# A normalize, shift and blur kernel: GpSimd waits for the last ten stores and clears its record of DMAs

## The chip, the cores and the metric

The kernel runs on one core of one Trainium2 chip. The metric is the device time of one launch in microseconds. A core has the engines TensorE (PE), VectorE (DVE), ScalarE (ACT), GpSimd (POOL) and SyncE (SP), each with its own program, and 16 DMA engines that they share. Engines and DMAs tell each other of finished work by semaphores; a DMA raises its semaphore by 16 when it has landed.

## The reference

The input x is float32 of 32 images, 384 channels, 64 by 64. Each image's channels are normalized in 32 groups of 12 channels (mean and variance over the group's channels and all positions). The 384 channels form 48 positions of 8 channels each. Each position has an offset near a multiple of 16 in both axes: its channels are shifted by the rounded offset, with zeros where nothing comes in, and then blurred by a 3 by 3 kernel that follows from the offset's fraction. The result is added to x.

```
g   = (x - mean_group(x)) / sqrt(var_group(x) + 1e-5)
d   = shift(g, round(offset))              # per position of 8 channels, zeros outside
k   = exp(-((j + fx)^2 + (i + fy)^2) / (2 * 0.5^2)), normalized to sum 1, fx, fy = offset - round(offset)
out = x + conv3x3(d, k)                    # one kernel per channel
```

## The kernel before

A tile holds 128 rows (16 images of one position, 8 channels) of 4096 floats, 16 KB for each partition; two chunks of images by 48 positions make 96 tiles (ALL). Ten tiles stand in SBUF at a time (SLOTS). Three tiles make a unit, in which whole groups of channels come together.

GpSimd moves the tiles: for each there is one indirect DMA that gathers its rows of x (load, L187) and one that scatters its rows into out (store, L192), each of 2 MB. It first issues ten loads. Then, for each tile n in turn, it waits for VectorE's last column tap of n (semaphore col_taps), issues the store of n, waits until the store of tile n - 1 has landed, and issues the load that takes that slot. Every slot has a semaphore for its loads (loaded0 to loaded9) and one for its stores (stored0 to stored9), twenty in all, allocated one after the other. Behind the store of tile 86 (counted from 0) the last load is issued, and from then on there are stores alone.

ScalarE sums the values and the squares of each tile (VectorE does it for two tiles of the first unit). TensorE adds the sums over a group's channels with mask matmuls. VectorE works out scale and shift of the unit, normalizes the tile into a padded buffer already shifted, applies two row taps (L412, L417) and three column taps (L439, L437) and adds these to the tile in place. SyncE issues six small loads at the start (row numbers, offsets, tables, masks) and then waits for the landing of the last ten stores (L182). Its waits are there so that the program doesn't end before the output is written.

All engines' programs stand in one block. At its exit each engine has a drain (an instruction that is held until that engine's older ones are done) and a barrier: a drain raises a semaphore, GpSimd waits for all of them and releases the others. The profile puts these under L95, a line of the surrounding code (with ctx:), and those of the program's start under L484. They aren't written in the kernel. landed(n) is the count that a slot's semaphore has once tile n has landed.

Of the kernel before, what the change touches and what calls it, by code (L numbers as in the profile page):

```python
# [29 lines left out]
ALL = CHUNKS * TILES  # L30
ALL_UNITS = CHUNKS * UNITS
SLOTS = 10
# [49 lines left out]
def norm_shift_blur(nc, x, offset, planned, steps, masks, rows, out):  # L82
# [12 lines left out]
    with ctx:  # L95
# [3 lines left out]
        def sem(name):  # L99
            return ctx.enter_context(nc.semaphore(name))  # L100
# [41 lines left out]
        loaded = [sem(f"loaded{s}") for s in range(SLOTS)]  # L142
        stored = [sem(f"stored{s}") for s in range(SLOTS)]
# [24 lines left out]
        def landed(n):  # L168

            return (n // SLOTS + 1) * 16  # L170

        @block.sync
        def _(sp):
            sp.dma_start(row_of[:], rows).then_inc(rows_in, 16)
            sp.dma_start(offs[:], offset.unsqueeze(0).broadcast_to([128, NP, 2])).then_inc(tables_in, 16)
            sp.dma_start(plan_sb[:], planned).then_inc(tables_in, 16)
            sp.dma_start(offs_p[:], offset).then_inc(tables_in, 16)
            sp.dma_start(steps_sb[:], steps).then_inc(tables_in, 16)
            sp.dma_start(mask[:], masks).then_inc(masks_in, 16)

            for n in range(ALL - SLOTS, ALL):
                sp.wait_ge(stored[n % SLOTS], landed(n))  # L182

        @block.gpsimd
        def _(pool):
            def load(n):
                pool.indirect_dma_start(tiles[:, n % SLOTS, :], None, x_rows,  # L187
                                        bass.IndirectOffsetOnAxis(ap=row_of[:, n:n + 1], axis=0)
                                        ).then_inc(loaded[n % SLOTS], 16)

            def store(n):
                pool.indirect_dma_start(out_rows, bass.IndirectOffsetOnAxis(ap=row_of[:, n:n + 1], axis=0),  # L192
                                        tiles[:, n % SLOTS, :], None).then_inc(stored[n % SLOTS], 16)

            pool.wait_ge(rows_in, 16)
            for n in range(SLOTS):
                load(n)
            for n in range(ALL):

                pool.wait_ge(col_taps, 1 + (n + 1) * COL_TAPS)  # L200
                store(n)

                if n and n - 1 + SLOTS < ALL:
                    pool.wait_ge(stored[(n - 1) % SLOTS], landed(n - 1))
                    load(n - 1 + SLOTS)

        @block.tensor
        def _(pe):
# [280 lines left out]
```

## Time and profile before

| | us |
|---|---|
| median of 3 runs | 976.11 |
| lowest and highest of them | 976.08 and 982.02 |
| the profiled execution | 978.52 |
| its span, from the first to the last instruction | 976.7 |

The span is counted from the first instruction of the kernel's program on any engine to the end of the last. The 1.8 us between the span and that execution's time lie outside of it. In the rows PE, DVE, ACT, POOL and SP are the engines; a q behind the name (POOLq) means that engine's sequencer, which executes waits, branches, drains and DMA issues. Instructions of the sequencer aren't counted as busy time.

### The profile page before, as it was taken

The numbers are of one execution on the slowest core, as the hardware profiler recorded it, in microseconds if no ns is written. First come the engines' busy times: TensorE is split into PE (matmuls) and PEld (weight loads), VectorE is DVE, ScalarE is ACT, GpSimd is POOL, SyncE is SP. The second block draws the span as 40 slices with busy tenths as digits, with TensorE's granted clock in tenths as the row PEclk, the third lists the DMA queues.
The fourth block names the chain that finished last, engine by engine and source line by source line (L and its number), as shares of the span: only waits on it lengthen the run. The fifth ranks groups of instructions, "written<-read, shape, count | busy, mean of one in ns | idle before, by whom it ended". The sixth has DMA issues, their size and how long they took to land.

```text
span 976.7 us, 3636 instructions
## 1 busy us (share of the span) xinstructions
PE 201.4 (21%) x896; PEld 195.9 (20%) x896; DVE 871.0 (89%) x940; ACT 714.3 (73%) x412; POOL 326.6 (33%) x196
## 2 busy tenths in 40 slices
PE   0331312212122121222202212212122122220120
PEld 0331312212122121222202212212122122220120
DVE  5389899999999999799999999999999979679990
ACT  3998959777687686878777786868778787878720
POOL 3032352443514333142315263252522423224320
DMA  8999999999999999999999999999999999999996
GB/s 358 428 368 421 420 422 414 424 404 395 415 426 411 405 423 412 424 421 429 429 424 419 417 415 416 421 407 429 418 419 419 417 428 427 422 431 406 428 429 280
DMA packets 28233, 403.48 MB, mean 413 GB/s; under 512 B 3506, under 2 KB 3506, under 8 KB 3634
## 3 DMA queue, kind: packets, MB, share of 16 engines
q0 software_dynamic: 27648, 402.67, 99.0%
q1 hardware_dynamic: 562, 0.57, 0.2%
q8 instruction: 7, 0.11, 0.0%
q14 instruction: 16, 0.13, 0.0%
HBM read 201.90 MB, written 201.33 MB: 413 GB/s over the span
## 4 chain that ended last, share of the span: by engine, by line
DVE 48%; DMA 39%; issue 5%; ACT 4%; POOL 3%; POOLq 0%; ACTq 0%; DVEq 0%
DMA out<-tiles,row_of 30%; DVE tiles L437 17%; DVE rowblur L412 8%; DMA tiles<-x,row_of 8%; DVE tiles L439 8%; DVE rowblur L417 8%; DVE normed L396 5%; POOL tiles L187 3%; ACT unread L242 3%; ACT unread L246 1%; DVE scale L351 0%; DVE shift L354 0%; DVE var_p L341 0%; DVE apart L335 0%; DVE apart L337 0%
## 5 line engine op out<-in xcount | busy, mean ns | idle before, releaser
L242 ACT ACTIVATE unread<-tiles 128x4096 uint8<-128x4096 f32 x94 | 339.9, 3616 | 167.6 <-DMA tiles<-x,row_of 167.0
L246 ACT ACTIVATE unread<-tiles,nmean_p 128x4096 uint8<-128x4096 f32 x94 | 348.7, 3709 | 3.0
L187 POOL DMA_INDIRECT tiles<-x,row_of x96 | 156.8, 1633 | 518.0 <-DMA out<-tiles,row_of 512.6
L437 DVE SCALAR_TENSOR_TENSOR tiles<-rowblur,ratio,tiles 128x735 f32<-128x735 f32 (+24 forms) x192 | 300.0, 1562 | 4.6
L216 PE MATMUL mean_ps<-nmean_p,mask 128*128 128x1 f32 x448 | 100.7, 353 | 562.7 <-ACT unread L242 535.3
L216 PEld LDWEIGHTS mean_ps<-nmean_p,mask 128*128 128x128 f32 x448 | 98.0, 330 | 565.3 <-ACT unread L242 538.0
L192 POOL DMA_INDIRECT out<-tiles,row_of x96 | 169.7, 1768 | 109.6 <-DVE tiles L437 85.3
L412 DVE SCALAR_TENSOR_TENSOR rowblur<-normed,ratio 128x784 f32<-128x784 f32 (+14 forms) x96 | 152.2, 1586 | 3.4
L439 DVE TENSOR_TENSOR tiles<-rowblur,tiles 128x784 f32<-128x784 f32 (+14 forms) x96 | 146.5, 1526 | 3.3
L417 DVE SCALAR_TENSOR_TENSOR rowblur<-normed,ratio,rowblur 128x752 f32<-128x752 f32 (+14 forms) x96 | 145.5, 1515 | 3.4
L216 PE MATMUL var_ps<-var_p,mask 128*128 128x1 f32 x448 | 100.7, 354 | 174.6 <-DVE var_p L341 174.6
L216 PEld LDWEIGHTS var_ps<-var_p,mask 128*128 128x128 f32 x448 | 98.0, 330 | 177.3 <-DVE var_p L341 177.3
L396 DVE TENSOR_SCALAR normed<-tiles,scale,shift 128x768 f32<-128x768 f32 (+7 forms) x96 | 87.4, 910 | 0.0
L254 ACT ACTIVATE std<-var_ps,eps 128x3 f32<-128x3 f32 x32 | 8.0, 250 | 49.3 <-PE var_ps L216 49.3
L332 DVE TENSOR_SCALAR nmean<-mean_ps 128x3 f32<-128x3 f32 x32 | 4.9, 155 | 29.2 <-PE mean_ps L216 29.2
L349 DVE RECIPROCAL rstd<-std 128x3 f32<-128x3 f32 x32 | 5.5, 171 | 20.8 <-ACT std L254 20.8
L242 ACT ACTIVATION_READ_ACCUMULATOR unread<-tiles 128x1 f32 x94 | 17.6, 187 | 0.0
L246 ACT ACTIVATION_READ_ACCUMULATOR unread<-tiles,nmean_p 128x1 f32 x94 | 17.5, 187 | 0.0
L315 DVE BATCH_NORM_STATS2 pieces<-tiles 128x6 f32<-128x512 f32 x16 | 9.7, 679 | 6.3 <-DMA tiles<-x,row_of 6.3
L393 DVE MEMSET normed<- 128x16 f32 (+3 forms) x96 | 8.5, 88 | 0.0
L341 DVE SCALAR_TENSOR_TENSOR var_p<-m_p,apart 128x3 f32<-128x3 f32 x32 | 5.2, 161 | 1.8 <-ACT unread L246 0.8
L354 DVE TENSOR_TENSOR shift<-scale,nmean 128x3 f32<-128x3 f32 x32 | 5.3, 164 | 1.1
(34 smaller groups left out, 25.7 us busy)
## 6 DMA issues: line engine op xcount, KB each, us to landing
tiles<-x,row_of POOLq DMA_INDIRECT x96, 14.9
out<-tiles,row_of POOLq DMA_INDIRECT x96, 17.6
mask<-masks SPq DMA_DIRECT2D x1, 448.0 KB, 3.2
row_of<-rows SPq DMA_DIRECT2D x1, 48.0 KB, 1.8
offs<-offset SPq DMA_DIRECT2D x1, 48.0 KB
plan_sb<-planned SPq DMA_DIRECT2D x1, 0.4 KB
offs_p<-offset SPq DMA_DIRECT2D x1, 0.4 KB
steps_sb<-steps SPq DMA_DIRECT2D x1, 12.0 KB
```

The source lines that it names most:

```text
L187: pool.indirect_dma_start(tiles[:, n % SLOTS, :], None, x_rows, bass.IndirectOffsetOnAxis(ap=row_of[:, n:n + 1], axis=0)).then_inc(loaded[ ...
L192: pool.indirect_dma_start(out_rows, bass.IndirectOffsetOnAxis(ap=row_of[:, n:n + 1], axis=0), tiles[:, n % SLOTS, :], None).then_inc(store ...
L216: last = nc.tensor.matmul(ps[:, k:k + 1], mask[:, PAIRS.index((j, k)), :], src[:, j:j + 1], start=(j == from_[0]), stop=(j == from_[-1]))
L242: nc.scalar.activation(unread[:], tiles[:, n % SLOTS, :], ACT.Identity, scale=-1.0 / HW, accum_out=nmean_p[:, i % 2, j:j + 1]).then_inc(nm ...
L246: nc.scalar.activation(unread[:], tiles[:, n % SLOTS, :], ACT.Square, bias=nmean_p[:, i % 2, j:j + 1], accum_out=m2_p[:, i % 2, j:j + 1]). ...
L315: nc.vector.bn_stats(pieces[:, e, :], tile[:, e, :]).then_inc(pieces_done, 1)
L393: nc.vector.memset(normed[:, 1 + ya:1 + yb, col:col + 1], 0.0).then_inc(edge_done, 1)
L396: nc.vector.tensor_scalar(normed[:, 1 + ya:1 + yb, 1 + xa:1 + xb], image[:, ya - oy:yb - oy, xa - ox:xb - ox], scale[:, i % 2, j:j + 1], s ...
L412: nc.vector.scalar_tensor_tensor(t[:, :, 1 + ea:1 + eb], g[:, :, 1 + ea + near:1 + eb + near], ratio[:, (near + 1) // 2, p, 0:1], g[:, :, ...
L417: nc.vector.scalar_tensor_tensor(t[:, :, 1 + fa:1 + fb], g[:, :, 1 + fa - near:1 + fb - near], ratio[:, (1 - near) // 2, p, 0:1], t[:, :, ...
L437: ins = nc.vector.scalar_tensor_tensor(y, t, ratio[:, (tap + 1) // 2, p, 1:2], y, ALU.mult, ALU.add)
L439: ins = nc.vector.tensor_tensor(y, t, y, ALU.add)
```

## The change

SyncE no longer waits for the last ten stores. GpSimd waits for them, behind its last store, and then executes dma_reset for the semaphores from loaded0 to stored9. [...] The barrier at the block's exit, with its own drain on GpSimd, stays.

```diff
@@ -178,9 +178,6 @@
             sp.dma_start(steps_sb[:], steps).then_inc(tables_in, 16)
             sp.dma_start(mask[:], masks).then_inc(masks_in, 16)
 
-            for n in range(ALL - SLOTS, ALL):
-                sp.wait_ge(stored[n % SLOTS], landed(n))
-
         @block.gpsimd
         def _(pool):
             def load(n):
@@ -203,6 +200,10 @@
                 if n and n - 1 + SLOTS < ALL:
                     pool.wait_ge(stored[(n - 1) % SLOTS], landed(n - 1))
                     load(n - 1 + SLOTS)
+
+            for n in range(ALL - SLOTS, ALL):
+                pool.wait_ge(stored[n % SLOTS], landed(n))
+            pool.dma_reset(range(loaded[0].num, stored[-1].num + 1))
 
         @block.tensor
         def _(pe):
```

## Rows read from the trace of the kernel before

**Rows 1.** The page: span, busy time, slices, the chain by engine, DMA issues

```profile
span 976.7 us, 3636 instructions
...
PE 201.4 (21%) x896; PEld 195.9 (20%) x896; DVE 871.0 (89%) x940; ACT 714.3 (73%) x412; POOL 326.6 (33%) x196
...
DMA  8999999999999999999999999999999999999996
...
DMA packets 28233, 403.48 MB, mean 413 GB/s; under 512 B 3506, under 2 KB 3506, under 8 KB 3634
...
DVE 48%; DMA 39%; issue 5%; ACT 4%; POOL 3%; POOLq 0%; ACTq 0%; DVEq 0%
...
tiles<-x,row_of POOLq DMA_INDIRECT x96, 14.9
out<-tiles,row_of POOLq DMA_INDIRECT x96, 17.6
```

**Rows 2.** Stages (from:to, length, busy us per engine, clock, DMA share, GB/s)

```profile
20.00:480.00 460.00, 100.68 (x448) 97.97 (x448) 420.14 (x445) 362.88 (x210) 152.97 (x86) 1.00 1.00 416
480.00:953.00 473.00, 100.71 (x448) 97.97 (x448) 440.08 (x463) 346.32 (x200) 162.96 (x95) 1.00 1.01 421
953.00:966.00 13.00, 0.00 (x0) 0.00 (x0) 0.31 (x1) 0.00 (x0) 0.95 (x1) 1.00 1.00 429
966.00:969.00 3.00, 0.00 (x0) 0.00 (x0) 0.00 (x0) 0.00 (x0) 0.00 (x0) 1.00 0.63 268
969.00:972.00 3.00, 0.00 (x0) 0.00 (x0) 0.00 (x0) 0.00 (x0) 0.00 (x0) 1.00 0.12 49
...
972.50:976.70 4.20, 0.00 (x0) 0.00 (x0) 0.00 (x0) 0.00 (x0) 0.00 (x0) 1.00 0.00 0
```

**Rows 3.** Line L192 from 953 us on: the last store, and its landing

```profile
L192 POOL DMA_INDIRECT out<-tiles,row_of x1: 952/952/952, 953.6 to 953.6; - x1
...
DMA to landing us min/median/max: 18.8/18.8/18.8
```

**Rows 4.** Line L182, SyncE's waits: count, duration ns, first and last start

```profile
L182 SPq EVENT_SEMAPHORE  x5: 17/28/28, 951.5 to 972.4; - x5
```

**Rows 5.** Line L95, the block's exit: duration ns min/median/max, first and last start

```profile
L95 POOLq EVENT_SEMAPHORE  x2: 17/17/17, 976.5 to 976.6; - x2
L95 PEldq DRAIN  x1: 3095/3095/3095, 935.6 to 935.6; - x1
L95 ACTq DRAIN  x1: 274/274/274, 938.8 to 938.8; - x1
L95 POOLq DRAIN  x1: 23129/23129/23129, 953.4 to 953.4; - x1
L95 DVEq DRAIN  x1: 58/58/58, 958.4 to 958.4; - x1
L95 SPq COMPARE_BRANCH  x1: 33/33/33, 972.5 to 972.5; - x1
L95 SPq DRAIN  x1: 7/7/7, 972.7 to 972.7; - x1
```

**Rows 6.** Timeline of GpSimd: start us, us, instruction, idle before it

```profile
912.80 1.82 POOL L187 DMA_INDIRECT tiles<-x,row_of  x1 [5.56 <-DMA out<-tiles,row_of]
...
953.59 0.95 POOL L192 DMA_INDIRECT out<-tiles,row_of  x1 [4.67 <-DVE tiles L437]
```

**Rows 7.** Line L484, the program's start: the same columns as rows 5

```profile
L484 SPq DRAIN  x1: 7/7/7, 0.0 to 0.0; - x1
...
L484 POOL MEMSET const-float32-0.0<- x1: 98/98/98, 0.2 to 0.2; 128x1 f32 x1
...
L484 POOLq DRAIN  x1: 188/188/188, 0.3 to 0.3; - x1
...
L484 POOL MEMSET const-uint8-127<- x1: 118/118/118, 0.3 to 0.3; 128x1 uint8 x1
```

**Rows 8.** DMA queues, 953 to 977 us: packets, MB, share of 16 engines

```profile
q0 software_dynamic: 455, 6.50, 63.5%
```

## The prediction

> **What bounds the kernel now.** I read the page first: VectorE is busy 89% of the span and the DMA engines are at nine tenths or more in almost all slices, at 413 GB/s [rows 1]. By stage the DMA share is 1.00 or more from 20 us to 966 us, whatever VectorE does [rows 2]. So the body goes at the pace of the transfers, with VectorE close behind; the chain of the page says the same (VectorE 48%, DMA 39%) [rows 1]. No instruction of the body is touched by the change: GpSimd's program is the same up to its last store, and SyncE's differs only behind its six loads. What can move is the end, and I read that instruction by instruction.
>
> The end goes like this. VectorE is done before 953.6 us, when GpSimd issues the last store (0.95 us) [rows 3]. This store lands 18.8 us after its start, which is 972.4 us [rows 3]. The table of stages shows the DMA engines full until 966 us, running out until 972 us, and idle from then on [rows 2]. SyncE's wait instructions for the ten stores (five instructions, two semaphores each) execute up to 972.4 us, the last of them at the last landing; its branch out of the block follows at 972.5 us and its own drain, of 7 ns, at 972.7 us [rows 4, 5]. TensorE's, ScalarE's and VectorE's drains stand at 935.6, 938.8 and 958.4 us, so they are over as well [rows 5]. One engine is missing: GpSimd's drain at the block's exit starts at 953.4 us and takes 23.129 us, so it ends at 976.5 us [rows 5]. Only then do the exchange of semaphores and the end come, at 976.7 us [rows 1, 5]. From the last landing to the end there are 4.3 us, in which no engine computes and no DMA moves [rows 2]; 976.5 - 972.4 = 4.1 us of these are GpSimd's drain, 0.2 us the exchange.
>
> **The change, part by part.**
> *SyncE's ten waits go.* They end at 972.4 us and SyncE is at the barrier by 972.7 us, 3.8 us ahead of GpSimd [rows 4, 5]. Hidden as they are, they are worth nothing. No engine leaves the block before GpSimd does, and GpSimd will have waited for the stores, so the end is still behind the last landing.
>
> *GpSimd gets the ten waits.* They stand behind its last store. What is queued behind them on GpSimd is only the reset, the exit's drain and the barrier; no load or store, because the last load is at 912.8 us and the last store at 953.59 us [rows 6]. The engines that wait for GpSimd here are the four others at the barrier, and they did so before. The last wait ends at the same landing, 972.4 us. A wait instruction of this kind took SyncE 28 ns [rows 4], and nine of ten waits are for stores that landed earlier. Last wait and branch together I take as SyncE's 0.1 us (972.4 to 972.5) [rows 4, 5].
>
> *The exit's drain starts later.* It starts at 953.4 us now and would start at 972.5 us or later. It loses 19 us of cover. What it costs there is the question of this case: all 23.1 us, the 4.1 us that stick out today, or almost nothing, according to what it does in them.
>
 Nearest rows: the cheapest drain of any engine, 7 ns on SyncE; GpSimd's drain at the program's start, with no transfer of GpSimd's yet behind it and four memsets (98 to 118 ns) in front, 188 ns [rows 7]; and GpSimd's last drain, 23.1 us less the 1.2 us up to the end of the store issue (953.59 + 0.95 - 953.4), 21.9 us [rows 5, 6]. So 0.01 to 21.9 us. It can't be below nothing by itself, but it can take away the drain behind it. I take 0.2 us, the start's drain, since the reset only forgets and, behind the ten waits, has nothing left in flight.
>
> *What is the long drain made of?* GpSimd's queue moves 6.50 MB behind 953 us [rows 8], 3.1 stores of 128 x 16 KB = 2.1 MB: when the drain starts, at most the last four of 192 DMAs are on their way. Two readings fit. (a) GpSimd goes through its record of DMAs entry by entry: 21.9 us / 192 DMAs = 0.114 us each (96 loads and 96 stores [rows 1]), and at 972.4 us there would be 4.1 / 0.114 = 36 entries left. The drain then is a matter of the length of the record, and the stores' landing has hardly to do with it. (b) It waits for the last landing and then needs 4.1 us of its own, a fixed cost or 0.2 us for each of the twenty semaphores. In both, if the reset empties the record, the drain behind it finds nothing, as at the program's start: 0.2 us.
>
> The Trainium skill says, in "VectorE: DVE Perf Modes", section "The DRAIN you can't avoid", that the drains around a kernel are boilerplate of some 12 ns, constant, on all five engines. By that rule there would be nothing to save and the time would stay. SyncE's 7 ns agree with it; GpSimd's 188 ns and 23,129 ns do not [rows 5, 7].
>
> **The sum.** Last landing 972.4 + wait and branch 0.1 + reset 0.2 + the way from branch to drain 0.2 (on SyncE 972.5 to 972.7 [rows 5]) + empty drain 0.2 + exchange to the end 0.2 (976.5 to 976.7) = 973.3 us for a span that was 976.7: 3.4 us less. The profiled execution took 978.52 us, 1.8 us more than its span, which lie outside the kernel's instructions and stay. So 978.5 - 3.4 = 975.1 us for that execution. It was 2.4 us above the median of the runs (976.11), which I take over as it is: 976.1 - 3.4 = **972.7 us**, 0.35% less. It is less than the 1% or so that a measurement of this kernel can tell from no change.
>
> **The rivals.**
> *R1, the uncovered walk (slower).* Reading (a) holds and the reset doesn't shorten the walk: either it goes through the record itself or the exit's drain still does. The walk then starts at 972.5 us, with all of today's cover gone: 972.5 + 21.9 + 0.6 for reset (or empty drain), way and exchange = 995.0 us of span, 18.3 us more, 994.4 us, +1.9%. For it: the drain is 23.1 us long, far more than the 4.1 us behind the last landing, and at least 188 of the 192 DMAs have landed when it starts [rows 8]. Against it: the reset needn't look at an entry to forget it. It decides from the point where the walk, begun at the last landing, costs more than the 4.1 us sticking out today: more than 36 entries at 0.114 us, of 192. Twice the walk (in the reset and in the drain) would be another 22 us; I give that no chance of its own.
>
> *R2, the same time.* The 4.1 us are a cost of any drain of GpSimd after busy queues, of the hardware or of bookkeeping that the reset doesn't clear; or the reset leaves out what the exit looks at, so that it doesn't do what it says. Then 972.5 + 0.2 + 0.2 + 4.1 + 0.2 = 977.2 us of span, 976.6 us. For it: the last landing and the drain's end are this near each other, as they would be by reading (b). Against it: GpSimd's other drain took 188 ns [rows 7]. The skill's rule above would also end here, at 976.1 us.
>
> *R3, a reset with a price.* It clears twenty semaphores one after the other, at up to the 0.2 us each of reading (b): up to 4.1 us in place of 0.2, so 972.7 to 976.6 us; in the middle 974.6 us.
>
> **How the numbers follow.** Forecast 62%, R3 10%, R2 15%, R1 10%, and 3% for something else. All but R1 lie within 1%. The runs of before spread from 976.08 to 982.02 us, and one execution was 2.4 us above the median, so each case gets some 2 us on either side: forecast 970.7 to 974.7, R3 up to 976.6, R2 up to 978.6. The range is 970.7 to 978.6 us: it leaves out R1 and the rest, 13%. Faster by over 1% needs 966.3 us, 6.1 us before the last landing of the profiled run, which the change can't reach: 2%. Slower by over 1% is R1 and a remainder, 11%. Within 1%: 87%.
>
> **What would show it.** In the profile after: SyncE reaches its drain within microseconds of its six loads; the ten waits stand on GpSimd, the last executed at the last landing; then two drains of GpSimd, the first with the reset's line. Both near 0.2 us: forecast, with some 0.9 us from the last landing to the end where 4.3 us are now. One of them at 22 us: R1. The second at some 4 us: R2; the first between 1 and 4 us: R3. The last landing itself should be at about 972 us as before, and the body's DMA share 1.00. A landing moved by more than 2 us would mean that the body changed, which nothing in this reading allows, and would make the prediction wrong even with the drains as forecast.

## The result, and the profile after

The changed kernel takes 971.12 us (median of 22 runs, 967.47 to 976.12), the kernel before 975.28 us in 22 runs (968.89 to 982.02). The ratio, worked out over all these runs and not as the quotient of the two medians (0.9957), is 0.9965, with a 95% interval of 0.9948 to 0.9982. That is 3.4 us less, with 1.8 to 5.1 us inside the interval: clear of noise, though under the 1% that the prediction set for telling a change from none. The profiled execution took 970.2 us for a span of 968.4 us; the same 1.8 us lie outside.

The page of the changed kernel, the lines that answer to [rows 1]:

```profile
span 968.4 us, 3636 instructions
...
PE 201.4 (21%) x896; PEld 195.9 (20%) x896; DVE 870.7 (90%) x940; ACT 714.2 (74%) x412; POOL 337.3 (35%) x196
...
DMA  8999999999999999999999999999999999999997
...
DMA packets 28233, 403.48 MB, mean 417 GB/s; under 512 B 3506, under 2 KB 3506, under 8 KB 3634
...
DVE 50%; DMA 35%; issue 5%; ACT 5%; POOL 3%; PE 0%; ACTq 0%; DVEq 0%; POOLq 0%
```

Its stages, which answer to [rows 2] (the last store is issued at 948.8 us here):

```profile
20.00:480.00 460.00, 103.57 (x462) 100.86 (x462) 424.10 (x450) 367.70 (x212) 159.81 (x88) 1.00 1.00 420
480.00:945.00 465.00, 97.79 (x436) 95.05 (x435) 432.95 (x454) 341.46 (x198) 166.77 (x94) 1.00 1.01 421
945.00:958.00 13.00, 0.00 (x0) 0.00 (x0) 3.40 (x4) 0.00 (x0) 0.95 (x1) 1.00 1.02 434
...
961.00:964.00 3.00, 0.00 (x0) 0.00 (x0) 0.00 (x0) 0.00 (x0) 0.00 (x0) 1.00 0.60 257
...
966.00:968.40 2.40, 0.00 (x0) 0.00 (x0) 0.00 (x0) 0.00 (x0) 0.00 (x0) 1.00 0.03 14
```

The body is the same work at the same full DMA share (1.00 and 1.01; 420 and 421 GB/s against 416 and 421). The end, line by line: first the last store (line L189 now), then the ten waits (L205), the reset (L206) and the block's exit (L95). They answer to [rows 3 to 5].

```profile
L189 POOL DMA_INDIRECT out<-tiles,row_of x1: 953/953/953, 948.8 to 948.8; - x1
...
DMA to landing us min/median/max: 19.1/19.1/19.1
```

```profile
L205 POOLq EVENT_SEMAPHORE  x5: 17/43/43, 948.6 to 967.9; - x5
```

```profile
L206 POOLq DRAIN  x1: 97/97/97, 968.0 to 968.0; - x1
```

```profile
L95 POOLq EVENT_SEMAPHORE  x2: 17/17/17, 968.2 to 968.3; - x2
L95 SPq DRAIN  x1: 122/122/122, 3.3 to 3.3; - x1
...
L95 POOLq DRAIN  x1: 40/40/40, 968.2 to 968.2; - x1
...
L95 PEldq EVENT_SEMAPHORE  x1: 51/51/51, 968.4 to 968.4; - x1
```

The last wait stands at the last landing, 948.8 + 19.1 = 967.9 us. Behind it come the reset (the first DRAIN), 97 ns, the exit's drain, 40 ns where there were 23,129 ns, and the exchange; the span ends at 968.4 us. So 0.5 us stand between the last landing and the end, where there were 4.3 us: 3.8 us less. SyncE is at its drain at 3.3 us and waits in the barrier for the rest.

The two spans differ by more, 976.7 - 968.4 = 8.3 us. The other 4.5 us lie ahead of the last landing (972.4 against 967.9 us), where no instruction was changed. The table of stages shows where: in the first stage the transfers went at 420 GB/s for 416, which over 460 us is some 4.4 us (an estimate). The kernel before does the same from run to run: its runs spread over 13 us, and a second profiled execution of it, below, had its last landing at 975.6 us. The ratio of many runs, not the two profiles' spans, carries the size of the gain. It agrees with 3.8 us (0.39%), and it can't tell 3.4 from 3.8 us.

### The profile page after: what moved, and what is told of

It reads as the page before. It is cut to its first block, busy times and chain, and to the rows that moved or that the text cites. A ratio compares the mean times of both kernels' runs of the same rounds, so it can differ in the third digit from the quotient of the medians.

```text
span 968.4 us, 3636 instructions
## 1 busy us (share of the span) xinstructions
PE 201.4 (21%) x896; PEld 195.9 (20%) x896; DVE 870.7 (90%) x940; ACT 714.2 (74%) x412; POOL 337.3 (35%) x196
## 4 chain that ended last, share of the span: by engine, by line
DVE 50%; DMA 35%; issue 5%; ACT 5%; POOL 3%; PE 0%; ACTq 0%; DVEq 0%; POOLq 0%
DMA out<-tiles,row_of 28%; DVE tiles L438 17%; DVE rowblur L413 9%; DVE tiles L440 9%; DVE rowblur L418 9%; DMA tiles<-x,row_of 7%; DVE normed L397 5%; ACT unread L243 4%; POOL tiles L184 2%; ACT unread L247 1%; DVE scale L352 0%; PE var_ps L217 0%; DVE shift L355 0%; DVE var_p L342 0%; DVE apart L336 0%
## 5 line engine op out<-in xcount | busy, mean ns | idle before, releaser
L184 POOL DMA_INDIRECT tiles<-x,row_of x96 | 162.0, 1687 | 488.7 <-DMA out<-tiles,row_of 483.6
L189 POOL DMA_INDIRECT out<-tiles,row_of x96 | 175.1, 1824 | 123.5 <-DVE tiles L438 101.0
L336 DVE TENSOR_TENSOR apart<-nmean,nmean_p 128x3 f32<-128x3 f32 x32 | 5.3, 167 | 1.1
```

## The experiments

The prediction left open what the long drain is made of, and with it why the reset helps: a walk through a record of DMAs (a), or a wait with a fixed price behind it (b). It also left open which half of the change does the work.

**The waits without the reset.** The changed kernel less its last line:

```diff
             for n in range(ALL - SLOTS, ALL):
                 pool.wait_ge(stored[n % SLOTS], landed(n))
-            pool.dma_reset(range(loaded[0].num, stored[-1].num + 1))
```

> The change without the reset: GpSimd waits for the last ten stores, then comes only the exit's plain drain. Theory A (a walk through the record of 192 DMAs at 0.114 us each, whatever has landed): the drain takes 21.9 us and starts behind the last landing, so from the last landing to the end there are 22.4 us, the span is 18 us longer than before's (4.3 us there) and the time about 993 us, ratio 1.019. Rival B (the drain waits for the last landing and then has 4.1 us of its own): the drain takes 4.1 us, from the last landing to the end 4.6 us, time within 0.1% of before's. Rival C (a drain that overlaps the landings costs 4 us because the transfers disturb it, and behind them costs nothing): the drain takes 0.04 to 0.2 us as in the changed kernel, and the waits alone are the gain: ratio 0.996.

982.85 us (9 runs) against 977.93 us for the kernel before on the same chip (12 runs); ratio 1.0034, 1.0007 to 1.0060. The waits and the exit:

```profile
L205 POOLq EVENT_SEMAPHORE  x5: 17/43/43, 955.4 to 974.5; - x5
```

```profile
L95 POOLq EVENT_SEMAPHORE  x2: 17/17/17, 982.9 to 983.0; - x2
...
L95 POOLq COMPARE_BRANCH  x1: 33/33/33, 974.6 to 974.6; - x1
L95 POOLq DRAIN  x1: 8068/8068/8068, 974.8 to 974.8; - x1
```

The drain takes 8.07 us behind the last landing (974.5 us), and the end comes 8.6 us behind it, at 983.1 us. So the waits alone cost 8.6 - 4.3 = 4.3 us, or 0.44%, which the interval holds: they take away the cover of a drain that is needed all the same. All three theories missed the number. It is neither 21.9 us (A) nor 4.1 (B) nor nothing (C). 8.07 us is what the drain costs when nothing is in flight, so of the 23.1 us in [rows 5] the other 15 us were covered by the issue of the last store and the wait for stores in flight.

**Three drains in a row.**

```diff
-            pool.dma_reset(range(loaded[0].num, stored[-1].num + 1))
+            pool.drain()
+            pool.drain()
```

> In place of the reset two plain drains of GpSimd, so with the exit's there are three, all behind the last landing. Theory A: the first walks the record (21.9 us) and empties it, the second and third take 0.04 to 0.2 us. Rival B with a cost that every drain pays: 4.1 us each, 12 us together. Rival B with a cost paid once: 4.1 us, then nothing. Rival C: all three under 0.2 us. If a walk doesn't empty the record, three times 21.9 us.

Line L206 is the first of them, L207 the second; the exit's drain is under L95:

```profile
L206 POOLq DRAIN  x1: 8068/8068/8068, 970.4 to 970.4; - x1
```

```profile
L207 POOLq DRAIN  x1: 34/34/34, 978.5 to 978.5; - x1
```

```profile
L95 POOLq DRAIN  x1: 34/34/34, 978.6 to 978.6; - x1
```

The first takes the same 8,068 ns to the nanosecond, the others 34 ns (one run, 980.65 us). The price is paid once: a plain drain leaves nothing for the next one. Theory A says so, and so does rival B with a cost paid once, both at another price. Which of them it is, this run can't tell; the runs with fewer DMAs do.

**A reset that names one semaphore.**

```diff
-            pool.dma_reset(range(loaded[0].num, stored[-1].num + 1))
+            pool.dma_reset(range(loaded[0].num, loaded[0].num + 1))
```

> The changed kernel, but the reset names only the first of the twenty semaphores. If the reset clears the whole record whatever its range, reset and exit's drain take 0.1 and 0.04 us as in the changed kernel. If it clears only what belongs to the semaphores named, the exit's drain has to walk the rest: 19/20 or, as the first semaphore has 10 of 192 DMAs, 182/192 of the full price, some 21 us by theory A, 3.9 us by rival B.

```profile
L206 POOLq DRAIN  x1: 74/74/74, 970.9 to 970.9; - x1
```

```profile
L95 POOLq DRAIN  x1: 40/40/40, 971.0 to 971.0; - x1
```

Reset 74 ns, exit's drain 40 ns, and the end at 971.2 us, 0.4 us behind the last wait at 970.8 us (one run, 973.03 us). As far as this drain goes, the reset forgets every DMA of GpSimd, whatever its range names. The twenty semaphores in the range cost 23 ns more than one (97 against 74, one profile each), where R3 allowed 0.2 us for each.

**The reset without the waits.** SyncE keeps its ten waits; GpSimd resets right behind its last store:

```diff
                 if n and n - 1 + SLOTS < ALL:
                     pool.wait_ge(stored[(n - 1) % SLOTS], landed(n - 1))
                     load(n - 1 + SLOTS)
 
+            pool.dma_reset(range(loaded[0].num, stored[-1].num + 1))
```

> SyncE keeps the ten waits, GpSimd has none, and resets right behind its last store, while four stores are still on their way. If the reset alone takes the drain away, reset and exit's drain on GpSimd are 0.1 and 0.04 us long and over by 955 us, the end follows SyncE's last wait by 0.6 us (its branch and drain, 0.3 us, and the exchange), so 3.7 us after the last landing are saved against before: ratio 0.996, as the changed kernel. Rival: the reset or the drain behind it waits for stores in flight, or isn't empty because these entries stay: the exit's drain ends at the last landing or up to 4 us behind it, as before.

972.16 us (10 runs) against 974.16 us (13 runs); ratio 0.9960, 0.9939 to 0.9982. SyncE's waits, the issue of the last store, the reset (L207) and the exit:

```profile
L182 SPq EVENT_SEMAPHORE  x5: 17/28/28, 950.0 to 971.0; - x5
```

```profile
951.63 0.95 POOL L192 DMA_INDIRECT out<-tiles,row_of  x1 [4.67 <-DVE tiles L439]
```

```profile
L207 POOLq DRAIN  x1: 1290/1290/1290, 951.4 to 951.4; - x1
```

```profile
L95 POOLq EVENT_SEMAPHORE  x2: 17/17/17, 971.2 to 971.3; - x2
...
L95 POOLq DRAIN  x1: 46/46/46, 952.7 to 952.7; - x1
...
L95 SPq COMPARE_BRANCH  x1: 33/33/33, 971.0 to 971.0; - x1
L95 SPq DRAIN  x1: 7/7/7, 971.2 to 971.2; - x1
...
L95 PEldq EVENT_SEMAPHORE  x1: 51/51/51, 971.3 to 971.3; - x1
```

The reset runs from 951.4 to 952.7 us and ends 0.1 us behind the issue of the last store (951.63 + 0.95 us): it waits for this issue and not for the landings, the last of which is at 971.0 us. GpSimd is done 18 us ahead of SyncE, and the end follows SyncE's last wait by 0.4 us. So the whole gain is the reset's, and moving the waits to GpSimd brings no time. What moving them is good for is that the reset then stands behind the last landing. Ahead of it, neither the reset nor the drain behind it (46 ns) holds GpSimd until the stores have landed. Here SyncE still holds the program, and GpSimd issues nothing more; what a DMA issued behind such a reset would meet wasn't tried.

**Fewer DMAs.** Three kernels with waits and no reset, and only the first 48, 24 or 12 of 96 tiles. They leave out the work on the others, whose part of the output isn't written. The edit, with // 2, // 4 and // 8:

```diff
-ALL = CHUNKS * TILES
-ALL_UNITS = CHUNKS * UNITS
+ALL = CHUNKS * TILES // 2
+ALL_UNITS = CHUNKS * UNITS // 2
...
-                          for n, p in enumerate(positions_in_order())], axis=1).astype(np.uint32),
+                          for n, p in enumerate(positions_in_order()[:ALL])], axis=1).astype(np.uint32),
```

> Only the first 48 of 96 tiles are worked on (the other half of the output isn't written), so GpSimd issues 96 DMAs in place of 192, on the same twenty semaphores; waits as in the change, no reset. Theory A with a price per DMA: the exit's drain takes half of what it takes with 192 DMAs, 11 us. A price per semaphore or a record of fixed length (a ring that is full in both cases): the same as with 192 DMAs, 22 us. Rival B: 4.1 us. Rival C: under 0.2 us.

> The same with 24 tiles (three quarters of the output aren't written), 48 DMAs of GpSimd. Theory F: 7.5 to 8.1 us for the exit's drain. Theory G: 4.0 us if the room is near 96 DMAs, the full 8 us if it is below 48.

> Only the first 12 of 96 tiles are worked on (seven eighths of the output aren't written): 24 DMAs of GpSimd on the same twenty semaphores; waits as in the change, no reset. With 192 DMAs the uncovered drain took 8.07 us, with 96 it took 7.91 us. Theory F (a cost per semaphore or per queue, not per DMA): still 7.5 to 8.1 us. Theory G (a record or ring with room for fewer than 96 DMAs, full in both earlier cases, walked at a price per entry): at most 24/96 of 7.9 us, 2.0 us, if the room is near 96, and more, up to 8 us, if it is smaller than 24.

The exit's drain on GpSimd (L95), with 96, 48 and 24 DMAs in this order (one run each, 507.76, 284.73 and 162.04 us):

```profile
L95 POOLq DRAIN  x1: 7905/7905/7905, 497.8 to 497.8; - x1
```

```profile
L95 POOLq DRAIN  x1: 3985/3985/3985, 278.2 to 278.2; - x1
```

```profile
L95 POOLq DRAIN  x1: 2020/2020/2020, 157.9 to 157.9; - x1
```

The 96 DMAs looked like theory F, a price that has nothing to do with their number (7.9 against 8.07 us), and the two smaller kernels overthrew it: 3.99 and 2.02 us are theory G. The slope is (7,905 - 3,985) / 48 = 81.7 ns a DMA, and (3,985 - 2,020) / 24 = 81.9 ns; what is left of 2,020 ns is 0.06 us. Theory G gives 0.082 us for each DMA in a record that holds only so many. By this price the 8,068 ns of the full kernel are (8.07 - 0.06) / 0.0817 = 98 entries of 192.

**Fewer semaphores.** SLOTS = 7 in place of 10, all tiles, no reset.

> All 96 tiles, but seven slots in place of ten, so fourteen semaphores in place of twenty for the same 192 DMAs; waits as in the change, for the last seven stores, no reset. Price per semaphore: the exit's drain takes 14/20 of 8.07 us, 5.6 us. Price per DMA, per queue or per DMA engine: 8.07 us as with ten slots. The body may slow down, which isn't what this run is for.

```profile
L95 POOLq DRAIN  x1: 7578/7578/7578, 1219.7 to 1219.7; - x1
```

7.58 us, not the 5.6 us of a price per semaphore, nor quite the 8.07 us of a price per DMA: by 0.0817 us it is 92 entries. How full the record is at the end depends on more than the number of DMAs. With fewer tiles in flight the body slowed, and the span grew to 1227.5 us (one run, 1229.33 us).

**DMAs split in two.** A quarter of the tiles again (three quarters of the output aren't written), but each load and store issued in two halves, on forty semaphores:

```diff
-                pool.indirect_dma_start(tiles[:, n % SLOTS, :], None, x_rows,
-                                        bass.IndirectOffsetOnAxis(ap=row_of[:, n:n + 1], axis=0)
-                                        ).then_inc(loaded[n % SLOTS], 16)
+                for h, idx, sems in ((0, row_of[0:64], loaded), (64, row_of_b[:], loaded_b)):
+                    pool.indirect_dma_start(tiles[h:h + 64, n % SLOTS, :], None, x_rows,
+                                            bass.IndirectOffsetOnAxis(ap=idx[:, n:n + 1], axis=0)
+                                            ).then_inc(sems[n % SLOTS], 16)
```

The stores likewise; every wait for a landing is doubled; row_of_b holds the lower 64 row numbers again, from partition 0 on.

> 24 of 96 tiles (three quarters of the output aren't written), no reset, waits on GpSimd as in the change, but each load and each store is issued as two DMAs of 64 rows, with semaphores of their own: 96 DMAs that hold the rows of 48. The same tiles with whole DMAs had an uncovered drain of 3.99 us. A price per DMA (0.082 us each): 7.9 us. A price per row or descriptor: 4.0 us.

```profile
L95 POOLq DRAIN  x1: 7905/7905/7905, 356.4 to 356.4; - x1
```

7,905 ns, the very number of the other kernel with 96 DMAs, which moved twice the bytes on half the semaphores. The price is per DMA, and neither rows nor bytes nor semaphores count here.

**Why 4.1 us stood behind the last landing.** A walk of 8.07 us that starts 19 us ahead of the last landing should be nearly over by then, if it goes in the order of issue. Three kernels with the exit of before: the kernel before itself once more, and with 24 and 48 tiles (the edit above; three quarters and half of the output aren't written).

> The kernel before, once more with a profile. The uncovered walk of the record takes 8.07 us, yet in the first profile 4.1 us of the drain stood behind the last landing. If this is fixed by how the drain goes about its record, it is 4.0 to 4.1 us again, whatever the span; if it depends on where each DMA happens to stand, it is another number between 0.1 and 8 us. The span itself may differ by several us, in the body.

> The kernel before with 24 of 96 tiles (three quarters of the output aren't written): 48 DMAs, SyncE waits, GpSimd's drain starts behind its last store and has some 7 us until the last landing. The uncovered walk of 48 DMAs took 3.99 us. Theory P (the record is gone through twice, 0.041 us an entry each time, the first time held until all has landed): 2.0 us of the drain stand behind the last landing. Rival M (once, in the order of places in a circular record, so that in the full kernel the last store stood in the middle after wrapping round; 48 DMAs don't wrap): the last store is the last entry, and 0.1 us stand behind. Rival N (the walk only begins when all has landed, and something else made it 4.1 us): 4.0 us.

> The kernel before with 48 of 96 tiles (half of the output isn't written): 96 DMAs, uncovered walk 7.91 us. Theory P: 3.95 us of the drain stand behind the last landing. Rival M: 0.1 us if 96 DMAs don't wrap. Rival N: 7.9 us.

Of the kernel before, a second time:

```profile
L182 SPq EVENT_SEMAPHORE  x5: 17/28/28, 954.7 to 975.6; - x5
```

```profile
L95 POOLq DRAIN  x1: 23358/23358/23358, 956.3 to 956.3; - x1
```

With 24 tiles (48 DMAs):

```profile
L182 SPq EVENT_SEMAPHORE  x5: 17/28/28, 234.7 to 278.5; - x5
```

```profile
L95 POOLq DRAIN  x1: 10159/10159/10159, 270.4 to 270.4; - x1
```

With 48 tiles (96 DMAs):

```profile
L182 SPq EVENT_SEMAPHORE  x5: 17/28/28, 475.1 to 502.9; - x5
```

```profile
L95 POOLq DRAIN  x1: 12132/12132/12132, 494.8 to 494.8; - x1
```

The last start on L182 is the last landing, and the drain's start and length give its end. All 192 DMAs: 956.3 + 23.4 - 975.6 = 4.1 us behind, as in the first profile, though the span was 979.9 us. 48 DMAs: 270.4 + 10.2 - 278.5 = 2.1 us of an uncovered 3.99 (the rounded starts leave 0.1 open). 96 DMAs: 494.8 + 12.1 - 502.9 = 4.0 us of 7.91. It is half of the uncovered price each time. The trace holds the starts in ns, of which these rows print a tenth of a us. By them it is 1.990, 3.950 and twice 4.031 us, within 4 ns of half of 3.985, 7.905 and 8.068 us. That is theory P's number. Rival M (0.1 us) and rival N (4.0 and 7.9 us) are out.

That the drain really goes through its record twice, the first time held until all has landed, is the reading that fits; no row shows the two passes themselves. A rival without a run of its own is that half of the DMAs are loads and half are stores, and that only the stores' entries, at the full 0.082 us, are left for after the last landing. With 24 and 48 tiles it gives the same numbers. In the full kernel it does so only if 49 of the 98 entries are stores. If the record holds the last 98 DMAs in order of issue, 53 of them are stores, because the last nine DMAs are stores alone, and that would be 4.3 us (an estimate) and not 4.03. This speaks for theory P as far as that "if" holds; a kernel with unequal numbers of loads and stores would decide it.

## Why the prediction was right, point by point

The end as [rows 3 to 5] show it was read rightly. The last engine in the barrier was GpSimd, held by its own drain and not by SyncE's waits, and these 4.1 us were what the change could take. That the reset empties what the exit's drain works off was a choice among readings at the time; the runs above bear it out.

The time itself, 971.12 us, came out 1.6 us under the forecast of 972.7. Of this 0.8 us is the starting point: the kernel before has its median at 975.28 us in 22 runs and had it at 976.11 in three. The rest is within what such medians move by.

- *SyncE's waits worth nothing, GpSimd's neither:* the reset without the waits gives the same gain (0.9960 against 0.9965), so where the waits stand doesn't matter once the drain is empty.
- *Reset 0.2 us:* 97 ns. *Empty drain 0.2 us:* 40 ns; the 188 ns of the program's start [rows 7] had the memsets' ends in them. *Way from branch to drain 0.2 us:* there is no branch of GpSimd between reset and drain in this profile, and the gap is under 0.1 us. Together the terms from last landing to end came to 0.5 us for 0.9, and the saving to 3.8 us for 3.4. The small terms were all taken too large, and that the ratio gives 3.4 us again is chance within its interval.
- *Reading (a) or (b):* neither as it stood. (a) had the kind of price right, one per DMA, which the reset makes needless; it was wrong that the landings have hardly to do with the drain. (b) had it right that the drain waits for the last landing and then needs 4.1 us of its own; it was wrong that this is a fixed cost or one per semaphore, since it is 2.0 us with 48 DMAs. The conclusion drawn from both, that an emptied record leaves nothing to do, held. The price in (a) was wrong in both factors: 0.114 us times 192 = 21.9 us was worked out from a drain that waited for stores in flight most of its time. It is 0.082 us for at most some 98 DMAs, 8.07 us. The "36 entries left" at the last landing were a division by the wrong price.
- *R1, the uncovered walk:* what R1 describes did happen, in the kernel with the waits and without the reset. It was priced at 18.3 us and measured 4.3 us. Had the reset not emptied the record, the change would have been some 0.4% slower, still within 1%, so the 10% that R1 had for slower by over 1% rested on the wrong price of the walk.
- *R2, the same time:* the cost belongs to GpSimd's record alone, and a drain with an empty record costs 34 to 46 ns even behind busy queues. The Trainium skill, "VectorE: DVE Perf Modes", section "The DRAIN you can't avoid", gives some 12 ns, constant, on all five engines, for the drains that the runtime puts around a kernel. The exit's drains here are the program's own, and the prediction stretched the rule when it counted them in: it doesn't fit them, with 34 to 46 ns on GpSimd when its record is empty and 2,020 to 8,068 ns when it isn't.
- *R3, a reset with a price:* twenty semaphores cost 23 ns more than one.
- *The last landing:* it came 4.5 us earlier in the profiled execution, more than the 2 us allowed. The kernel before moved its own by 3.2 us between two profiles (972.4 and 975.6 us) with nothing changed, so the bound of 2 us was too tight. By the prediction's own words this would have made it wrong. The ratio over 22 runs of each, 3.4 us, leaves no room for 3.8 us at the end and 4.5 us more in the body (8.3 us; the interval ends at 5.1), so the shift of this one profile isn't the change's.

## What to carry to other kernels

Read the end of a kernel by its barrier: list each engine's drain at the exit and ask which is last. If GpSimd has issued many DMAs, its plain drain costs 0.082 us for each that is still in its record, 8 us at most in these runs. Half of it stood behind the last landing even where the drain started 8 to 19 us ahead of it. A reset of 0.1 us takes this away. Put it behind waits for everything that GpSimd issued, as here; if it stands ahead of the landings, some other engine has to wait for them. A wait that is moved in front of such a drain without the reset makes the kernel slower, by taking the drain's cover; and with a few DMAs there is little to win (24 cost 2 us, of which half, 1 us, would be exposed, an estimate).

## What the runs showed of the hardware that wasn't expected

- GpSimd's plain drain, begun when all has landed, costs 81.7 to 81.9 ns for each of its earlier DMAs: 2.02, 3.99 and 7.91 us for 24, 48 and 96. It levels off between 96 and 192 DMAs (8.07 us, 98 entries' worth; with seven slots 7.58 us, 92 entries' worth). So room is made in the record while DMAs are issued; when, and how much at a time, these runs don't show.
- The price is the same to the nanosecond for 96 DMAs of 128 rows and for 96 of 64 rows (7,905 ns).
- Half of the price falls behind the last landing when the drain starts 8 to 19 us ahead of it: 1.99 of 3.99, 3.95 of 7.91 and twice 4.03 of 8.07 us. Why it is half isn't shown.
- The reset doesn't wait for DMAs in flight (it was done by 952.7 us, with the last landing at 971.0 us), though it waits for the issue of a store that is under way, and it clears all of GpSimd's DMAs as far as the next drain is concerned, with one semaphore in its range as with twenty.
